# Cross-attention with a routed FFN on one core: raw scores started two pairs a step and two units ahead, one stacking transfer per half, all transfers of the attention units issued by Sync

## The diff under test

- Each step makes two pairs of raw scores. Pairs 4 to 15 of the next unit fall into steps 0 to 5, pairs 0 to 3 of the unit after it into steps 6 and 7. The maxima (mx) get a buffer per parity of the unit.
- The transpose of the maxima moves from step 7 to step 6, values from the end of the unit to step 1, the q projection (now of unit u+3) from step 0 to step 3, the k projection (u+3 as well) from step 1 to the end of step 7; the transpose for the gate and its logits move one step later. The last product of a unit is done in step 0 of the next one.
- q and k share one tile. The split parts are written to DRAM once for each stacked block (6 blocks of 128 KB a side instead of 3), in the stacked order, with channels laid out by dimension; one transfer then loads the 96 rows of q and k of four heads, instead of six, and one the mask rows; one instead of three sends the rows of the maxima.
- Sync issues the transfers that ScalarE issued inside the units.
- The running counts of rows per expert are kept as a sum of the choice matrices (on GpSimd) and multiplied in by TensorE; several small VectorE operations of the choice are merged or dropped.

```diff
-SHARE = [2, 3, 2, 3, 3, 2, 1, 0]
+NPAIR = 16
+LEAD = 4
...
+def pairs_of(n, s):
+
+
+    first = LEAD + 2 * s
+    if first < NPAIR:
+        return [first, first + 1] if has(n + 1) else []
+    return [first - NPAIR, first - NPAIR + 1] if has(n + 2) else []
+
+
+def unit_of(n, m):
+
+    return n + 1 if m >= LEAD else n + 2
+
+
 def tile_events(n):
-    ev, m = [], 0
-    for s, k in enumerate(SHARE):
-        if has(n + 1):
-            ev += [("max", m + j) for j in range(k)]
-            m += k
-        if s == 0 and has(n + 2):
+    ev = []
+    for s in range(8):
+        max_ = [("max", m) for m in pairs_of(n, s)]
+        if s == 7:
+            ev += max_[:1] + ["ranks"] * has(n - 2) + max_[1:] + ["k"] * has(n + 3)
+            continue
+        ev += max_
+        if s == 1 and has(n + 1):
+            ev.append("v")
+        if s == 3 and has(n + 3):
             ev.append("q")
-        if s == 1 and has(n + 2):
-            ev.append("k")
-        if s == 3 and has(n - 2):
+        if s == 4 and has(n - 2):
             ev.append("xT")
-        if s == 4 and has(n - 2):
+        if s == 5 and has(n - 2):
             ev.append("logits")
-        if s == 7:
-            ev += ["maxT"] * has(n + 1) + ["ranks"] * has(n - 2) + ["v"] * has(n + 1)
+        if s == 6 and has(n + 1):
+            ev.append("maxT")
     return ev
...
-                for side, buf in ((0, qs[half(w)]), (1, ks[half(w)])):
-                    for first, n, part in RUNS:
-                        if side == 0:
-                            src = split_d[half(w), 0, part:part + 1, :, heads, :].broadcast_to([n, D, 4, T])
-                        else:
-                            src = split_d[half(w), 1, 0:n, :, heads, :]
-                        sp.dma_start(buf[D * first:D * (first + n), heads, :],
-                                     src.rearrange("i d h t -> i d (h t)")).then_inc(stacked[g].sem, 16)
-                    sp.dma_start(buf[BIAS_ROW:BIAS_ROW + 1, heads, :],
-                                 mrow_d[side:side + 1, batch(w):batch(w) + 1, :].broadcast_to([1, 4, T])
-                                 ).then_inc(stacked[g].sem, 16)
+                sp.dma_start(qk[half(w)][0:BIAS_ROW, :, heads, :],
+                             stack_d[half(w), :, :, :, heads, :].rearrange("s i d h t -> (i d) s h t")
+                             ).then_inc(stacked[g].sem, 16)
+                sp.dma_start(qk[half(w)][BIAS_ROW:BIAS_ROW + 1, :, heads, :],
+                             mrow_d[batch(w):batch(w) + 1]).then_inc(stacked[g].sem, 16)
+
+            def keep_split(u, side):
+
+                w = u + 3 - side
+
+                if (due := stacked[1].at(w - 3, "g")) is not None:
+                    sp.wait_ge(stacked[1].sem, due)
+                sp.wait_ge(split[side].sem, split[side].at(u, 3))
+                for first, n, part in RUNS:
+                    if side == 0:
+                        src = parts[:, 0, part:part + 1, :].broadcast_to([P, n, T])
+                    else:
+                        src = parts[:, 1, 0:n, :]
+                    sp.dma_start(stack_d[half(w), side, first:first + n].rearrange("i d h t -> (d h) i t"), src
+                                 ).then_inc(split_kept[side].sem, 16)
+
+            def store_product(u, g):
+                sp.wait_ge(pv_out.sem, pv_out.at(u, g))
+
+                if (due := den_in.at(u - 1, "d")) is not None:
+                    sp.wait_ge(den_in.sem, due)
+                if (due := post_in.at(u - 1, "p")) is not None:
+                    sp.wait_ge(post_in.sem, due)
+                sp.dma_start(pv_d[half(u), g].rearrange("h r t -> (h r) t"), ov[:, g, :]
+                             ).then_inc(pv_kept[g].sem, 16)
...
             def unit(u):
                 if has(u + 1):
-
-                    sp.wait_ge(split_kept.sem, split_kept.at(u - 1, "split"))
                     stack(u + 1, 1)
                 if half(u) and has(u + 3):
                     load_ctx(u)
@@ -356,37 +426,44 @@
                 for n in (2 * u - 2, 2 * u - 1):
                     if 0 <= n < WRING * CHUNKS:
                         load_expert(sp, n // CHUNKS, n % CHUNKS)
+                if has(u - 1):
+                    store_product(u - 1, 1)
                 if has(u + 2):
-                    w = u + 2
-
-                    for g in range(2):
-                        if (due := stacked[g].at(u - 2 + g, "g")) is not None:
-                            sp.wait_ge(stacked[g].sem, due)
-                    for side in range(2):
-                        sp.wait_ge(split.sem, split.at(u, (side, 3)))
-                        for i in range(3):
-                            sp.dma_start(split_d[half(w), side, i].rearrange("d h t -> h d t"),
-                                         parts[:, side, i, :]).then_inc(split_kept.sem, 16)
-                    sp.wait_ge(split_kept.sem, split_kept.at(u, "split"))
-                    stack(w, 0)
+                    keep_split(u, 1)
+                if has(u - 1):
+                    load_product(u)
+                if has(u - 2):
+                    store_x1(u)
+                if has(u - 1):
+                    store_recip(u)
+                if has(u + 2):
+                    sp.wait_ge(split_kept[0].sem, split_kept[0].at(u - 1, "k"))
+                    sp.wait_ge(split_kept[1].sem, split_kept[1].at(u, "k"))
+                    stack(u + 2, 0)
+                if has(u):
+                    store_product(u, 0)
+                if has(u - 1):
+                    load_recip(u)
+                if has(u + 3):
+                    keep_split(u, 0)
                 if has(u + 1):
                     w = u + 1
                     sp.wait_ge(drained.sem, drained.at(u, "maxT"))
 
                     if (due := scored.at(u - 1, (7, 3))) is not None:
                         sp.wait_ge(scored.sem, due)
-                    for i in range(3):
-                        sp.dma_start(qs[half(w)][MAX_ROW + i:MAX_ROW + i + 1, :, :]
-                                     .rearrange("o h (c t) -> o (h c) t", t=P),
-                                     mxt[32 * i:32 * i + 32, :]).then_inc(maxrows.sem, 16)
+                    sp.dma_start(qs[half(w)][MAX_ROW:MAX_ROW + 3, :, :].rearrange("o h (c t) -> o (h c) t", t=P),
+                                 mxt[:, :]).then_inc(maxrows.sem, 16)
...
 
-                w = u + 1
+                w = unit_of(u, m)
                 if m % 8 == 0:
-                    pe.wait_ge(stacked[m // 8].sem, stacked[m // 8].at(u - 1 + m // 8, "g"))
+                    pe.wait_ge(stacked[m // 8].sem, stacked[m // 8].at(u, "g"))
                 t = slot(u, ("max", m))
                 for i in range(2):
...
-                w = u + 2
+                w = u + 3
...
-                nc.tensor.matmul(t[:, 0, 0:E], upper[:, :], selb[:, :], start=True, stop=True)
-                nc.tensor.matmul(t[:, 0, E:2 * E], ones[:, :], selb[:, :], start=True, stop=True
+
+                if (due := summed.at(u, "s")) is not None:
+                    pe.wait_ge(summed.sem, due)
+                nc.tensor.matmul(t[:, 0, 0:E], ones[0:1, :], first[:, :], start=True, stop=False)
+                nc.tensor.matmul(t[:, 0, 0:E], upper[:, :], selb[:, :], start=False, stop=False)
+                nc.tensor.matmul(t[:, 0, 0:E], ones[:, :], before[:, :], start=False, stop=True
                                  ).then_inc(ready.sem, 1)
...
             def unit(u):
-                m = 0
-                for s, n in enumerate(SHARE):
-                    todo = list(range(m, m + n)) if has(u + 1) else []
-                    m += n
+                for s in range(8):
+                    todo = pairs_of(u, s)
                     if has(u):
                         scores(u, s, 0)
                         scores(u, s, 1)
-                    if todo:
-                        raw_scores(u, todo.pop(0))
+                    for m in todo[:1]:
+                        raw_scores(u, m)
                     if has(u):
                         scores(u, s, 2)
                         scores(u, s, 3)
+                    if s == 0 and has(u - 1):
+                        product(u - 1, 7)
+                    if s and has(u):
+                        product(u, s - 1)
                     if s == 7:
+                        ranks(u)
+                    for m in todo[1:]:
+                        raw_scores(u, m)
+                    if s == 1:
+                        values(u)
+                    if s == 3:
+                        project(u, 0)
+                    if s == 4:
+                        transpose_tokens(u)
+                    if s == 5:
+                        logits(u)
+                    if s == 6:
                         transpose_maxima(u)
-                    if has(u) and s:
-                        product(u, s - 1)
-                    for j in todo:
-                        raw_scores(u, j)
-                    if s < 2:
```

(199 more changed lines are left out.)

209 lines of the change are left out of this document (67 added, 142 removed).

## The program it belongs to

```python
q = Wq @ layernorm(x) + bq;  k = Wk @ ctx + bk;  v = Wv @ ctx + bv     # per batch, 256 x 512
dot = einsum('bhdt,bhds->bhts', q, k) / 4                              # 16 heads, 512 x 512
dot = mask * dot - (1 - mask) * 1e6
amap = softmax(dot, axis=-1) * mask
x = x + einsum('bhts,bhds->bhdt', amap, v).reshape(b, 256, 512)
h = layernorm(x)                                                       # 2048 rows of 512
top-2 of softmax(h @ gate.T), weights renormalised
x = x + sum over the two experts of weight * (silu(h @ w1g.T) * (h @ w1u.T)) @ w2.T    # inner size 352
```

## The kernel as it stood

| | before |
|---|---|
| median of 3 runs | 1050.11 us (1049.32 to 1053.42) |
| profiled execution | 1049.48 us, span 1047.7 us |
| PE busy | 847.7 us (81%) |
| DVE busy | 546.1 us (52%) |
| ACT busy | 312.8 us (30%) |
| POOL busy | 368.3 us (35%) |
| DMA queue q1 (Sync) | 69.65 MB, 24.7% of 16 engines' span |
| DMA queue q10 (ScalarE) | 36.98 MB, 11.7% |

### Profiler output for the unedited kernel

The page is one execution under the profiler, slowest core; times in us unless marked ns, Lnnn a source line. Parts: engine busy times, 40 slices in busy tenths (PEclk is TensorE's granted clock), DMA queues, the critical chain, the costliest instruction groups (busy, mean ns, idle before and its releaser), DMA issues. The chain is left out here.

```text
span 1047.7 us, 13045 instructions
## 1 busy us (share of the span) xinstructions
PE 847.7 (81%) x3720; PEld 371.2 (35%) x3721; DVE 546.1 (52%) x1133; ACT 312.8 (30%) x615; POOL 368.3 (35%) x380
## 2 busy tenths in 40 slices
PE   2077978988988788789888888515999999999995
PEld 0022323322332232233233222213555555555552
DVE  3084767767777578667767875241232323322222
ACT  0003554544455345355445556400000000000000
POOL 6244225535634635734733622230111111111111
PEclk9567998998999899999999999856999999999998
DMA  6422553654654645654453442232353544544332
GB/s 170 118 65 65 151 161 117 177 149 129 195 153 123 183 112 161 186 141 106 143 151 101 123 131 78 89 114 66 61 137 66 143 104 99 143 107 96 60 60 40
DMA packets 73257, 125.08 MB, mean 119 GB/s; under 512 B 15712, under 2 KB 29552, under 8 KB 73208
## 3 DMA queue, kind: packets, MB, share of 16 engines
q1 hardware_dynamic: 39432, 69.65, 24.7%
q10 hardware_dynamic: 26032, 36.98, 11.7%
q0 software_dynamic: 7744, 17.86, 8.9%
HBM read 77.34 MB, written 46.72 MB: 118 GB/s over the span
## 5 line engine op out<-in xcount | busy, mean ns | idle before, releaser
L697 DVE TENSOR_REDUCE mx<-tile 128x2 f32<-128x1024 f32 x256 | 306.6, 1216 | 125.6 <-PE tile L975 121.7
L585 ACT ACTIVATE pr<-sc 128x512 f32<-128x512 f32 x512 | 267.7, 603 | 271.7 <-PE sc L962 271.2
L975 PE MATMUL tile<-ks,qs 97*128 97x512 bf16 x512 | 164.2, 414 | 38.3 <-DMA ks<-mrow_d 28.1
L962 PE MATMUL sc<-qs,ks 100*128 100x512 bf16 x512 | 164.2, 402 | 36.8 <-DMA qs<-mxt 27.7
L1265 POOL DMA_INDIRECT out_dram<-y,ids x36 | 56.1, 1558 | 283.9 <-DVE ids L1190 279.8
L991 PE MATMUL pvb<-pr,vp 128*32 128x512 f32 x1024 | 142.0, 628 | 0.0
L485 POOL TENSOR_TENSOR att<-num,rb 128x512 f32<-128x512 f32 x16 | 20.2, 1265 | 270.0 <-DMA rb<-recip_d 270.0
L1315 PE MATMUL dp<-wring,at 128*128 (+1 forms) x216 | 102.2, 609 | 13.4 <-DVE at L1200 13.4
L1245 ACT ACTIVATE sg<-gp 128x352 f32<-128x352 f32 x36 | 16.7, 463 | 292.0 <-PE up L1294 292.0
L975 PEld LDWEIGHTS tile<-ks,qs 97*128 97x128 bf16 x512 | 41.8, 102 | 171.6 <-DVE mx L697 71.5
L962 PEld LDWEIGHTS sc<-qs,ks 100*128 100x128 bf16 x512 | 49.2, 103 | 141.5 <-ACT pr L585 64.7
(11 more groups left out here) (117 smaller groups left out, 731.0 us busy)
## 6 DMA issues: line engine op xcount, KB each, us to landing
split_d<-parts SPq DMA_DIRECT2D x96, 128.0 KB
wring<-w_dram SPq DMA_DIRECT2D x32, 352.0 KB, 5.1
xl<-routed_d ACTq DMA_DIRECT2D x38, 257.0 KB, 2.7
pv_d<-ov ACTq DMA_DIRECT2D x32, 256.0 KB, 3.6
qs<-split_d SPq DMA_DIRECT2D x32, 192.0 KB
ks<-split_d SPq DMA_DIRECT2D x32, 192.0 KB
xin<-x_dram SPq DMA_DIRECT2D x16, 256.0 KB, 9.6
cin<-ctxt_dram SPq DMA_DIRECT2D x8, 512.0 KB, 4.9
```

The source lines that it names most:

```text
L585: nc.scalar.activation(pr[s % 2][:, j, :], sc[(32 * u + 4 * s + j) % NSC][:, :], ACT.Exp, scale=SCALE).then_inc(exped.sem, 1)
L697: dve.tensor_reduce(mx[:, 2 * j:2 * j + 2], t[:, :, :], X, ALU.max, negate=True).then_inc(drained.sem, 1)
L962: nc.tensor.matmul(sc[(32 * u + 4 * s + j) % NSC][:, :], ks[half(u)][0:ALL_ROWS, h, c * P:c * P + P], qs[half(u)][0:ALL_ROWS, h, :], start ...
L975: last = nc.tensor.matmul(t[:, i, :], qs[half(w)][0:RAW_ROWS, h, c * P:c * P + P], ks[half(w)][0:RAW_ROWS, h, :], start=True, stop=True)
```

## Forecast, written ahead of the run

TensorE was taken to set the pace in the units, waiting between stretches of work for the rows of the maxima and PSUM slots. The terms 25 + 19 + 8 - 5 = 47 us less gave 1003 us, range 972 to 1042.

## On the chip

Faster: a run takes 7.1% less time than it did.

The changed kernel takes 976.84 us (median of 4 runs, 971.90 to 979.15) against 1050.17 us; the ratio is 0.929 (95% interval 0.925 to 0.933), 73 us less. The profiled execution is the shortest of the four (971.9 us), so differences between the two profiles are about 5 us larger than that of the medians.

The account below looks back on a forecast made before the run.

Parts of the forecast that it names:

- its ceiling: In the units: 32.7 us a unit at full clock against 37.65, so at most about 75 us over 15 units.
- The wait for the rows of the maxima: At a unit's first score tile on TensorE: 25 of the 27.7 us of wait were expected to go.
- The step that failed: Transpose of the maxima one step earlier: at a landing time of 2.4 us, a step covers the transfer.
- The clock: TensorE's clock in the units: with the long gaps gone it stays nearer to 1.00, another 8 us less.
- The waits for slots: TensorE's waits for PSUM slots: two pairs a step let VectorE empty them in time, 19 us less.
- The three waits that the prediction halved: Projections, logits and gate transposes waiting for maxima: half of 37.6 us, 19 us, was expected to go.
- The 5 us set aside for costs: Added for twice the split bytes stored, one queue, three rank matmuls instead of two, and the start: 5 us.
- the way to 1080 us: q's stores queue ahead of the maxima rows and stacked halves: TensorE loses 2 to 3 us a unit; slower: 0.13.

## Afterwards

### Why the prediction was right in direction, too small in size and wrong in its mechanism

The prediction said 1003 us (972 to 1042), faster by 47 us; measured were 976.84 us, 73 us faster. Faster was right, and its ceiling was close: it read from a stretch at full clock that 32.7 us a unit were to be had, and the units now take 32.85. The time fell near the lower end of the range, one step of the reasoning was wrong, and two terms of the sum were mis-sized.

**The wait for the rows of the maxima: right size, wrong cause.** The prediction let 25 of its 27.7 us go, because the transpose of the maxima came a step earlier. In the two profiles it fell from 27.7 to 1.5 us, so the number came out, by luck. For with that wait taken away in the kernel before (the rows sent to partitions that no score matmul reads), it took 1057.0 us against 1051.7: TensorE then waited 27.1 us for the stacked parts of q and k, which the first raw pair of the unit needs. The step that failed is that the transpose, moved one step ahead, covers the landing of 2.4 us and so removes the wait. With the transpose back where it was, and the transfers and projections as changed, the wait was 9.1 us: the earlier transpose accounts for 7.6 of the 26 us. The rows of the maxima were late because the transfers ahead of them were. The same unit on three engines, kernel before, shows it. GpSimd, the split of k, and behind it the next unit's work up to the split of q:

```profile
321.83 1.66 POOL L470 TENSOR_SCALAR parts<-qkf 128x512 bf16<-128x512 f32 x1
...
326.39 1.21 POOL L478 TENSOR_TENSOR parts<-rest,parts 128x512 bf16<-128x512 f32 x1
348.19 1.26 POOL L485 TENSOR_TENSOR att<-num,rb 128x512 f32<-128x512 f32 x1 [20.60 <-DMA rb<-recip_d]
...
357.90 1.52 POOL L470 TENSOR_SCALAR parts<-qkf 128x512 bf16<-128x512 f32 x1
```

Sync's transfers:

```profile
321.94 7.46 SPq L368 DMA_DIRECT2D split_d<-parts  x6
332.69 1.90 SPq L341 DMA_DIRECT2D qs<-split_d  x3
...
339.42 1.83 SPq L379 DMA_DIRECT2D qs<-mxt  x3
```

TensorE, and the next unit's q projection behind its wait:

```profile
348.51 1.04 PE L962 MATMUL sc<-qs,ks 100*128 100x512 bf16 x2 [5.26 <-DMA qs<-mxt]
...
351.90 3.38 PE L1007 MATMUL tile<-xh,wq_s 128*128 128x512 f32 x4
```

k is split until 327.6 us, stored, and loaded into the stacked tiles by transfers issued from 332.69 to 337.3 us. The rows of the maxima are issued at 339.42 us, and TensorE goes on only at 348.51; their landing was 2.4 us in the median. Then the next unit's q and k are projected and split, and it begins again: a ring once round a unit. The Trainium skill, "DMA: Bandwidth & Descriptors", section "Queues, rings and completion order", says that on each DMA engine the descriptors of an issuing engine's row are taken up in ring order. The trace agrees so far as rows of 8 KB, issued behind 768 KB of stacked parts, released TensorE 9 us after the first of them was issued. But the place in the ring is not all of it: the reciprocals (rb), which ScalarE issued in a queue of its own at 336.78 us, landed no earlier: GpSimd, which waited for them, went on at 348.19.

That landing closes the ring a second way. Behind k's split GpSimd does not go on to the next q: it first waits for the reciprocals, then works (9.7 us here) on the residual, the values and the routing, and only then splits. Its waits between the first and the last score tile, kernel before:

```profile
POOL att L485 <- DMA rb<-recip_d: 247.7, 14, 22.5
...
POOL parts L470 <- DVE qkf L797: 14.9, 6, 9.6
```

and changed kernel:

```profile
POOL parts L554 <- DVE qkf L827: 127.5, 17, 11.0
...
POOL att L569 <- DMA rb<-recip_d: 42.1, 15, 11.2
```

In the kernel before, from 200 us on, no split waited for its projection: each stood behind the landing of the reciprocals. The projections were close behind, though: in the unit shown VectorE had written q at 356.07 us and its split began at 357.90; it had written k at 362.20, and that split began at 363.46.

**Main cause.** Before the change a ring of split, store, load and split again held up the start of the units; the changed kernel does not wait for it. When GpSimd's split was made 9.6 us a unit longer, the kernel before took 1183.2 us, 130 more, and its waits for transfers rose from 27.7 to 125.4 us; the changed kernel took 1023.4 us, 47 more, and its waits for transfers rose from 1.5 to 4.9 us. (What it paid went another way: VectorE waited 29.4 us instead of 1.0 for a small operation of GpSimd behind k's split.) GpSimd was busy for 261 of 581 us in the kernel before, which hid that it stood in the ring. The change projects and splits q and k further ahead, k at the head of GpSimd's unit and q at its end, with the work on the reciprocals behind both, so that a late stack no longer holds up the unit's start. Whether the earlier projections or the new order of GpSimd opened the ring was not separated. With the lead of raw scores, their pacing and the earlier transpose undone and all this kept, the kernel took 1004.7 us, which is 47 of the 73 us; waits for transfers were 9.1 us. With the ring merely shortened in the kernel before (three of four split operations a side left out) it took 1033.0 us, 20 less. What the other 27 of the 47 us are was not separated: the product of step 7 carried into the next unit, ScalarE without transfers and the shorter VectorE chains are all among them, and from the last score tile to the end 5.4 us were saved between the two profiles.

**The clock: undersized.** The prediction gave it 8 us. From the first score tile to the last, the granted clock stood at half (1.2 GHz instead of 2.4) for 65.7 us before and 25.4 us after, with TensorE busy in nearly all of it, so it cost 32 us of work before and 12.5 us after: 20 us came back. That is 12 of the 26 us between the 47 forecast and the 73 measured. A ceiling could have been had from the profile before: a mean of 0.94 over 581 us makes 0.06 x 581 = 35 us, had all of it come back. It goes with the gaps: with the ring lengthened 185.7 us were at half clock, with it shortened 40.0. Short gaps count as well: of the 14 stretches at half clock that began in the units before, eight stood behind waits for slots of 1.0 us at most. Another 5.4 us were saved behind the last score tile, and TensorE waited 4.8 us less for ScalarE; the sum had a term for neither.

**The waits for slots: 19 us expected, 14 us measured**, and not where they were expected. The three waits that the prediction halved (projections, logits and gate transposes, 37.6 us) went almost wholly, to 1.0 us, but the transpose of the maxima and the raw scores now wait in their place; all waits of TensorE for VectorE's maxima fell from 42.8 to 29.1 us in the units. What two pairs a step are worth stays open: with 3, 1, 3, 1, 3, 1 pairs in steps 0 to 5 the kernel took 980.5 us against 976.8, with 12.9 us more of slot waits but only 4.5 us at half clock instead of 25.4, so two effects nearly cancel. Undoing the lead, the pacing and the earlier transpose cost 28 us, with slot waits of 47.3 us, waits for transfers 7.6 us longer and for ScalarE 6.6 us instead of 3.4.

**The 5 us set aside for costs: not seen as such.** The start came out the same (first score tile at 84.4 and 84.2 us) with more work done in it, and twice the stored bytes and a single queue did not bring back the wait for the maxima, which was the way to 1080 us that the prediction named. There was a cost that it did not name: with the merged transfers cut up again, six and two for one and one, the changed kernel took 961.2 us, 16 less.

### What to carry to other kernels

Before crediting a change with a wait, ask what else lands at the same moment: where two transfers are late together, the row in the list of waits names only the last, and removing it gives nothing. Follow the late transfer back round the loop, through engines that look half idle and through the order of their work, and test it by making one member of the ring longer. And price a gap of TensorE by the granted clock as well as by its length: in the kernel before, work at half clock cost 32 us and the waits for transfers 27.7 us. When two variants take the same time, look whether their clocks do too.

### What the runs showed of the hardware

VectorE's small casts take 0.18 us alone and up to 1.3 us while GpSimd works. In one unit of the changed kernel, VectorE:

```profile
306.26 1.06 DVE L743 CAST mxp<-mx 128x32 bf16<-128x32 f32 x1
...
307.61 1.11 DVE L750 CAST mxp<-mxr 128x32 bf16<-128x32 f32 x1
```

GpSimd at the same time:

```profile
306.01 1.27 POOL L569 TENSOR_TENSOR att<-num,rb 128x512 f32<-128x512 f32 x1 [1.20 <-DMA rb<-recip_d]
307.36 1.33 POOL L577 TENSOR_TENSOR x<-att,xr 128x512 f32<-128x512 f32 x1
```

Each cast ends within 0.05 us of the end of a GpSimd operation (307.32 and 307.28, 308.72 and 308.69), and so do all 22 of the 32 casts of this kernel that took longer than 0.25 us. In the kernel before, GpSimd sat waiting for its reciprocals at that point, no operation of its own overlapped a cast, and all 16 of each cast took 0.17 to 0.18 us; with the transfers cut up GpSimd's operations came after the casts in most units. The Trainium skill, "SBUF — State Buffer", section "SBUF: two separate sides", describes a port pair that VectorE (in its two-port modes or with two SBUF inputs) and GpSimd take as an exclusive lock for a whole instruction; the common ends in this trace agree. That the 16 us of the cut-up transfers come from here is not shown. Between the two profiles, which are 8 us apart, the transpose of the maxima waits 11.7 us less, other waits grow by 6.8 us, and the clock costs 5 us less; no run moved GpSimd's operations alone.
